# Cross attention with stacked score rows and turned probabilities in a perceiver layer

**Trace summary.** One profiled execution on the slowest core, in us unless ns is written; L12 is line 12 of the kernel. 1 busy time (PEld: TensorE's weight loads), 2 busy tenths in 40 slices (PEclk: granted clock), 3 DMA queues, 4 the chain that ended last, 5 costly groups with the idle time before them and its releaser, 6 DMA issues.

```text
span 308.1 us, 6793 instructions
## 1 busy us (share of the span) xinstructions
PE 260.5 (85%) x2633; PEld 209.8 (68%) x2633; DVE 184.2 (60%) x451; ACT 149.5 (49%) x330; POOL 44.1 (14%) x71
## 2 busy tenths in 40 slices
PE   2699999787798878867685995999999999998970
PEld 2556766455676656656374794989999998887850
DVE  3899976898879799897644307543555633220011
ACT  1328988945545545553357433454664432443210
POOL 3897400000301220130230000000000000000000
PEclk9799999889969979995699565799999999999996
DMA  7759008344000000000000392069400000000002
GB/s 233 145 181 365 2 7 269 118 157 138 1 2 2 1 2 3 0 2 0 0 2 2 116 338 94 2 228 318 138 2 2 2 3 0 2 3 2 2 5 72
DMA packets 18070, 22.82 MB, mean 74 GB/s; under 512 B 3353, under 2 KB 15729, under 8 KB 18033
## 3 DMA queue, kind: packets, MB, share of 16 engines
q1 hardware_dynamic: 18034, 22.31, 22.1%
HBM read 21.79 MB, written 0.52 MB: 72 GB/s over the span
## 4 chain that ended last, share of the span: by engine, by line
PE 64%; DVE 19%; issue 5%; ACT 4%; POOL 4%; DMA 1%; PEldq 1%; PEld 0%; DVEq 0%; ACTq 0%; POOLq 0%
PE ps L924 14%; PE ps L909 11%; PE ps L781 5%; PE ps L875 4%; PE ps L606 3%; PE ps L617 3%; DVE qbd_lo L1312 3%; PE ps L957 3%; PE ps L662 3%; DVE nmax L1269 3%; PE ps L640 2%; PE ps L649 2%; DVE pT_lo L1274 2%; PE ps L805 2%; DVE wp L1248 1%
## 5 line engine op out<-in xcount | busy, mean ns | idle before, releaser
L924 PE MATMUL ps<-wp,hidden 128*128 128x256 f32 (+1 forms) x192 | 50.4, 392 | 1.9 <-issue 1.9
L1146 ACT ACTIVATE hidden<-ps,biasT 128x128 f32<-128x128 f32 x96 | 27.5, 369 | 31.0 <-PE ps L909 31.0
L1471 DVE CAST yp<-y 128x256 f16<-128x256 f32 x12 | 3.5, 294 | 62.3 <-ACT y L1155 62.3
L909 PE MATMUL ps<-xg,wp 128*128 128x128 f16 x576 | 39.6, 222 | 0.0
L909 PEld LDWEIGHTS ps<-xg,wp 128*128 128x128 f16 (+1 forms) x576 | 35.9, 100 | 4.6
L924 PEld LDWEIGHTS ps<-wp,hidden 128*128 128x128 f32 x192 | 33.3, 190 | 5.4 <-issue 2.5
L1045 ACT ACTIVATE prob<-ps,nmax 128x256 f32<-128x256 f32 x64 | 27.1, 479 | 18.9 <-DVE nmax L1269 18.9
L1269 DVE TENSOR_REDUCE nmax<-ps 128x2 f32<-128x512 f32 x32 | 22.0, 687 | 9.2 <-PE ps L651 8.8
L1274 DVE TENSOR_TENSOR pT_lo<-ps,pT_hi 128x512 f16<-128x512 f32 x32 | 21.9, 683 | 2.0 <-ACT pT_hi L1053 1.8
L662 PE MATMUL ps<-ident,prob 128*128 128x128 f32 x128 | 22.8, 307 | 0.0
L1053 ACT CAST pT_hi<-ps 128x512 f16<-128x512 f32 x32 | 19.0, 595 | 4.2 <-PE ps L662 4.1
(11 more groups left out here) (207 smaller groups left out, 562.1 us busy)
## 6 DMA issues: line engine op xcount, KB each, us to landing
stage<-in_L_ffn_w_dram SPq DMA_DIRECT2D x8, 1024.0 KB, 5.5
wp<-in_L_ffn_w_dram SPq DMA_DIRECT2D x8, 1024.0 KB, 8.4
ctx_ring<-in_ctx_dram SPq DMA_DIRECT2D x4, 512.0 KB, 4.7
stage<-in_L_ffn_rw_dram SPq DMA_DIRECT2D x1, 1024.0 KB, 5.8
xs<-in_x_dram SPq DMA_DIRECT2D x1, 512.0 KB, 4.0
out_dram<-xn SPq DMA_DIRECT2D x4, 128.0 KB, 2.1
wraw<-in_L_xattn_q_w_dram SPq DMA_DIRECT2D x1, 256.0 KB, 4.3
wraw<-in_L_xattn_k_w_dram SPq DMA_DIRECT2D x1, 256.0 KB, 4.5
```

Of the source, the lines that this page charges most:

```text
L909: m = pe.matmul(ps[:, 2 + half, i * P:(i + 1) * P], weights(expert(b), wl, dc * HID + hc * P, P), xg[:, b % 2, xl, dc, :], start=(n == 0), ...
L924: m = pe.matmul(ps[:, 4, 0:D], hidden32[:, b % 2, hc, :], second_weights(expert(b), hc), start=(hc == 0), stop=(hc == HC - 1))
L1146: m = act.activation(hidden32[:, b % 2, 4 * half + i, :], ps[:, 2 + half, i * P:(i + 1) * P], ACT.Silu, bias=bias, scale=1 / WSCALE)
```

**Old kernel.**

| quantity | value |
|---|---|
| median of 3 runs | 310.68 us (309.69 to 311.08) |
| the profiled execution | 309.8 us, its span 308.1 us |
| PE busy | 260.5 us, 85% |
| PEld busy | 209.8 us, 68% |
| DVE busy | 184.2 us, 60% |
| ACT busy | 149.5 us, 49% |
| POOL busy | 44.1 us, 14% |
| transfers | 22.82 MB in 18070 packets |

**Reference program.**

```
x = x + cross_attention(layernorm(x), ctx, mask)    # x (8,64,256), ctx (8,256,256), 16 heads of 16
x = x + self_attention(layernorm(x))                # 8 heads of 32, q, k, v by low rank U V
x = x + moe(layernorm(x))                           # router 256->1024->8, top 2 of 8 experts, 256->1024->256

def cross_attention(h, c, mask):
    q, k, v = h @ q_w.T + q_b, c @ k_w.T + k_b, c @ v_w.T + v_b     # split into heads
    scores = where(mask > 0, -inf, q k^T / sqrt(16))
    return softmax(scores) v
```

**Patch.** A step of cross attention becomes one pair of heads of one tile (two batch elements), and rows are tokens. The parts of the queries (high, low, high) and of the keys (high, high, low) are stacked along the contraction: three parts x 16 rows for each of two batch elements, plus two rows for the mask, in all 98 rows, so that one product gives a head's scores. The stacks are made by transfers to DRAM and back. The scores are formed twice: plainly, for the maxima, 12 steps ahead, and turned, with keys on the rows, starting from a product that brings in the maxima. ACT takes the exponential of the turned scores and casts the high part; POOL forms the low part. Self attention multiplies heads of 32 rows directly, without the copies with zeros. The order of the loads at the start and the steps at which the first expert weights are split change too. The router and the experts keep their code, apart from bank numbers.

```diff
+    NS = NT * PER
+    LEAD = 12
+    STACK = 3 * XD
+    ROWS = 2 * STACK + 2
+    SPLIT_AT = (20, 23, 26)
     ROUTER_AT = (1, 1, 1, 1, 1, 1, 1, 1)
     TAIL = NT - 1
     EXTRA = 2 * NTOK // P - 1
...
+            def stack_keys(n):
+                for l, part, out, stored_l in ((0, kT_hi, k_hi_out, k_hi_stored), (1, kT_lo, k_lo_out, k_lo_stored)):
+                    sp.wait_ge(out, DC * (n + 1))
+                    sp.dma_start(k_d[l, n].rearrange("(c p) m -> p c m", p=P), part[:, n % 2]).then_inc(stored_l, 16)
+                for l, stored_l in ((0, k_hi_stored), (1, k_lo_stored)):
+                    sp.wait_ge(stored_l, 16 * (n + 1))
+                    src = k_d[l, n].rearrange("(h d) (j m) -> d h j m", d=XD, j=2)
+                    for i in ((0, 1), (2,))[l]:
+                        for j in range(2):
+                            r = STACK * j + XD * i
+                            sp.dma_start(kstack[r:r + XD, :, n, :], src[:, :, j, :]).then_inc(in_k[n], 16)
+            def stack_queries():
+                for l, part, out in ((0, qh, q_hi_out), (1, ql, q_lo_out)):
+                    sp.wait_ge(out, DC)
+                    sp.dma_start(q_d[l].rearrange("(c p) n -> p c n", p=P), part[:, :, :]).then_inc(q_stored, 16)
+                sp.wait_ge(q_stored, 32)
+                for i, l in enumerate((0, 1, 0)):
+                    src = q_d[l].rearrange("(h d) (j n) -> d h j n", d=XD, j=2)
+                    for j in range(2):
+                        r = STACK * j + XD * i
+                        sp.dma_start(qstack[r:r + XD, :, j].rearrange("d h q t -> d h (q t)"),
+                                     src[:, :, j, :]).then_inc(in_q, 16)
+            load_weight(1, k_w)
             for a, r in ((q_b, 0), (k_b, DC)):
                 sp.dma_start(brow[r:r + DC, :], a.rearrange("(c p) -> c p", p=P)).then_inc(in_brow, 16)
...
+            load_context(0)
+            load_weight(2, v_w)
+            load_weight(0, q_w)
+            sp.dma_start(xs[:, :, :], x.rearrange("(t b) s d -> (b s) t d", b=2)).then_inc(in_x, 16)
...
+            load_context(2)
+            sp.wait_ge(mask_ready, 1)
+            sp.dma_start(mask_d.rearrange("j (t m) -> (j t) m", t=NT), mask16[:, :]).then_inc(mask_stored, 16)
+            sp.wait_ge(zeroed, 2)
+            for j in range(2):
+                r = 2 * STACK + j
+                sp.dma_start(qstack[r:r + 1, :, j].rearrange("o h q t -> o h (q t)"),
+                             qconst[:, :].unsqueeze(1).broadcast_to([1, XH, NT * SQ])).then_inc(in_const_rows, 16)
+            sp.wait_ge(mask_stored, 16)
+            for j in range(2):
+                r = 2 * STACK + j
+                sp.dma_start(kstack[r:r + 1].rearrange("o h t m -> o h (t m)"),
+                             mask_d[j:j + 1].unsqueeze(1).broadcast_to([1, XH, NT * SK])).then_inc(in_const_rows, 16)
+            stack_keys(0)
+            sp.wait_ge(ct_done, 4)
+            load_context(3)
+            stack_queries()
+            first_layer(0)
+            stack_keys(1)
+            first_layer(1)
+            stack_keys(2)
+            stack_keys(3)
+            first_layer(2)
...
+            def probs_low(s):
+                pool.wait_ge(p_hi_ready, s + 1)
+                if s >= 3:
+                    pool.wait_ge(pv_done, s - 2)
+                pool.tensor_tensor(p_lo[:, s % 3, :], prob[:, s % 3, :], p_hi[:, s % 4, :], ALU.subtract).then_inc(p_lo_ready, 1)
...
+            def queries(t, h):
+                return qstack[0:ROWS, h, :, :, t].rearrange("r j q -> r (j q)")
+            def scores(s):
+                t, u = divmod(s, PER)
+                if s == 0:
+                    pe.wait_ge(consts, CONSTS)
+                    pe.wait_ge(in_q, 6 * 16)
+                    pe.wait_ge(in_const_rows, 4 * 16)
+                    pe.wait_ge(q_hi_out, DC)
+                    pe.wait_ge(q_lo_out, DC)
+                if u == 0:
+                    pe.wait_ge(in_k[t], 6 * 16)
+                wait_place_free(pe, score_place(s))
+                bank = place_bank(score_place(s))
+                for i in range(2):
+                    m = pe.matmul(ps[:, bank, i * SK:(i + 1) * SK], queries(t, 2 * u + i), kstack[0:ROWS, 2 * u + i, t, :],
+                                  start=True, stop=True)
                 m.then_inc(sc_done, 1)
-            def turn_probs(h):
-                pe.wait_ge(exp_ready, h + 1)
-                if h >= 2:
-                    pe.wait_ge(pt_lo_out, h - 1)
-                else:
+            def turn_maxima(t):
+                place = t * (PER + 1) + PER
+                wait_place_free(pe, place)
+                pe.wait_ge(max_parts, t + 1)
+                pe.transpose(ps[0:2 * XH, place_bank(place), 0:P // 2].bitcast(F16),
+                             nmax_parts[:, t % 2].rearrange("p l h -> p (l h)"), ident16[:, :]).then_inc(max_turned, 1)
+            def turned_scores(s):
+                t, u = divmod(s, PER)
+                if u == 0:
+                    pe.wait_ge(max_rows, t + 1)
+                if s == 0:
                     pe.wait_ge(v_lo_out, 8)
-                for kt in range(2):
-                    for i in range(2):
-                        m = pe.transpose(ps[:, 4 + h % 2, (2 * kt + i) * P:(2 * kt + i + 1) * P],
-                                         prob[:, h % 4, i, kt * P:(kt + 1) * P], ident[:, :])
-                m.then_inc(pt_done, 1)
-            def times_values(h):
-                b, c = divmod(h // 2, DC)
-                if h == 0:
-                    pe.wait_ge(m_out, 1)
-                elif h % HB == 0:
-                    pe.wait_ge(on_ready, b)
-                pe.wait_ge(pt_lo_out, h + 1)
+                if s >= 2:
+                    pe.wait_ge(exp_ready, s - 1)
                 for i in range(2):
-                    o = c * PAIRS + 2 * (h % 2) + i
-                    dst = ps[:, 6, o * 2 * VW:(o + 1) * 2 * VW]
+                    dst = ps[:, 4 + s % 2, 2 * i * P:(2 * i + 2) * P]
+                    pe.matmul(dst, select_head[:, 2 * u + i, :], nmax_rows[:, t % 2, :].unsqueeze(1).broadcast_to([P, 2, P]),
+                              start=True, stop=False, skip_group_check=True)
+                    for kt in range(2):
+                        m = pe.matmul(dst[:, kt * P:(kt + 1) * P],
+                                      kstack[0:ROWS, 2 * u + i, t, kt * P:(kt + 1) * P], queries(t, 2 * u + i),
+                                      start=False, stop=(kt == 1), skip_group_check=True)
+                m.then_inc(st_done, 1)
+            def times_values(s):
+                t, u = divmod(s, PER)
+                half, v = divmod(u, PER // 2)
+                if s == 0:
+                    pe.wait_ge(ct_lo_out, 8)
+                if t and v == 0:
+                    pe.wait_ge(on_ready, 2 * (t - 1) + half + 1)
+                pe.wait_ge(p_hi_ready, s + 1)
+                pe.wait_ge(p_lo_ready, s + 1)
+                for i in range(2):
+                    dst = ps[:, half, (2 * v + i) * 2 * VW:(2 * v + i + 1) * 2 * VW]
                     n = 0
                     for kt in range(2):
-                        vh = v_hi[:, 2 * b + kt, 2 * o:2 * o + 2, :]
-                        vl = v_lo[:, 2 * b + kt, 2 * o:2 * o + 2, :]
-                        for lhs, rhs in ((pT_lo, vh), (pT_hi, vl), (pT_hi, vh)):
-                            m = pe.matmul(dst, lhs[:, h % 4, kt, i, :], rhs, start=(n == 0), stop=(n == 5))
+                        cols = slice((2 * i + kt) * P, (2 * i + kt + 1) * P)
+                        vh = v_hi[:, 4 * t + kt:4 * t + kt + 3:2, 2 * u + i, :]
+                        vl = v_lo[:, 4 * t + kt:4 * t + kt + 3:2, 2 * u + i, :]
+                        for lhs, rhs in ((p_lo[:, s % 3, cols], vh), (p_hi[:, s % 4, cols], vl), (p_hi[:, s % 4, cols], vh)):
+                            m = pe.matmul(dst, lhs, rhs, start=(n == 0), stop=(n == 5))
                             n += 1
                 m.then_inc(pv_done, 1)
...
-            def shift_heads(t, src):
-                for j in range(2):
-                    for h2 in range(2):
-                        rhs = src(j)
-                        dst = ps[64 * j:64 * j + 64, 7, 0:D].rearrange(
-                            "q (o h d) -> q o h d", h=2, d=rhs.shape[-1])[:, :, h2, :]
-                        m = pe.matmul(dst, ident[:, 64 * h2:64 * h2 + 64], rhs, start=True, stop=True)
-                return m
-            def shift_cross(t):
-                pe.wait_ge(on_ready, 2 * t + 2)
-                if t:
-                    pe.wait_ge(x2_ready, t)
-                shift_heads(t, lambda j: on[:, 2 * t + j, :, :]).then_inc(sh_done, 1)
...
+                for r in range(4):
+                    m2, h2 = divmod(r, 2)
+                    rows = slice(DH * r, DH * (r + 1))
+                    if m2:
+                        pe.wait_ge(ssc_bank, 2 * t + h2 + 1)
+                    for c in range(DC):
```

(202 more changed lines are left out.)

800 lines of the change are left out of this document (341 added, 459 removed).

**Outcome.** The kernel now needs 3.5% more time.

The kernel became slower: a median of 322.3 us (320.4 to 326.5) against 310.9 us (309.7 to 311.8), a ratio of 1.035 with an interval of 1.027 to 1.043. The profiled executions took 323.4 and 309.8 us, with spans of 321.7 and 308.1 us. The run of 326.5 us was in a slower state of the chip, and the ratio is formed without it.

What follows compares the result with a forecast made beforehand. The prediction took DVE to bound the cross attention steps, with PE close behind. It summed 310.7 - 15 (steps) - 4 (start) + 6 (detour and maxima) - 3 (last tile) = 295 us, range 282 to 308.

Steps and rivals of the forecast that it cites:

- DVE as the bound of the steps: Cross attention, 32 steps of 3.0 us: DVE bounds them, busy for 35.48 of 40 us, with PE close behind at 34.09 us.
- No engine needs over 2.1 us; I expect 2.5 us a step.: Cross attention after the change: at most 2.1 us of work per engine, 2.5 us a step with waits of four engines.
- 15 us of forecast gain: Cross attention: 32 steps at 2.5 us take 80 us, 15 us gained.
- Prices of instructions: Each cross attention step: maxima 0.69 us on DVE, exponential and cast about 0.65 us each on ACT, POOL's low parts 1.4 us.
- The start: Before cross attention: 4 us gained and 6 us lost.
- the detour through DRAM and the maxima: Start: keys' and queries' way through DRAM and twelve maxima ahead, 8 us partly overlapping the projections, 6 us lost.
- earlier loads: Start: POOL's 2.75 us on the chain go and context comes earlier, 4 us gained.
- The last tile: Last tile's self attention, on the path: it loses its DVE copies, 3 us gained.
- The way to the other side: Cross attention: exponential, cast, POOL, values chain exceeds two steps; 3.1 us a step, ending at 315 us; slower given 0.13.

**Why the prediction was wrong.**

Forecast were 295 us, faster; measured were 322.3 us against 310.9 us, slower by 3.5%. **The main cause: the first product of probabilities and values came 19.3 us later than before (70.5 against 51.2 us), mostly because the maxima of twelve steps and what they wait for stand ahead of it, and the 32 steps of cross attention, which were to repay it, became only 3.1 us shorter (92.7 against 95.8 us), because the engines stand still between steps for a tile's self attention: eight steps with it take 27.2 and 30.8 us, against 27.0 and 26.0 us before, though eight steps without it took 14.5 us.**

**What bounds the kernel.** The forecast took DVE as the bound of the steps, since it was busy for 35.5 of 40 us. That was the step that failed first. The change did take that work away: over the 32 steps DVE's busy time fell from 82.7 to 58.3 us. Where self attention is interleaved, a step went from 3.1 to 3.4 us all the same. A chain of dependent pieces (normalise, turn, project, split, score, exponential, turn, split, values, normalise, turn) crosses PE, ACT, DVE and POOL, and each engine, working in program order, stands still for it between two steps. With the self attention taken out of the steps and done behind them, it took 18.2 us a tile alone, and the 32 steps fell to 57.9 us. That it paced the steps before the change as well is not shown. The Trainium skill, PSUM — Partial Sum Buffer, section "Engine vs sequencer instructions", says that the queues of ScalarE, VectorE and GpSimd are strictly first in, first out, and that products on TensorE run in program order; the trace agrees: PE waited 13.0 of the 75 us from 88 to 163 us for the normalised tiles, with scores for later steps behind that wait in the program that did not need them.

**"No engine needs over 2.1 us; I expect 2.5 us a step."** The sum of work was sound: after the change PE, the busiest engine, worked for 2.0 us a step, and without the self attention a step took 1.8 us. Adding the work of self attention to each engine, and 20% for waits, was the step that failed: the waits were 0.9 us a step and not 0.4, since latency and not work was the price; measured were 2.9 us a step, and 15 us of forecast gain became 3.

**Prices of instructions.** These held: maxima 0.69 us, exponential and cast 0.60 and 0.62 us where 0.65 was said, POOL's low parts 1.31 us where 1.4 was said.

**The start.** Forecast was a net loss of 2 us (6 lost by the detour through DRAM and the maxima, 4 gained by earlier loads); it was 19.3. Two terms were too small. Twelve plain scores with their maxima stand ahead of the first turned scores, and some ahead of the last projection of values on PE. With the first weights loaded behind the keys the first values product came at 66.2 us; with all plain scores and maxima left out besides, it came 13.8 us earlier, at 52.4 us, 1.2 us later than before the change. And the keys' store, 2.1 us for a transfer of that size when nothing stands before it, took 9.3 us behind the queries' gathers and 1 MB of weights; with four buffers for the keys instead of two, so that the last keys need not wait for it, the kernel took 317.5 us instead of 322.3, and the first values product came at 64.3 us. The two parts are coupled, as the maxima ahead wait in DVE's order for the same keys; how much of the 13.8 us is their own work and how much this wait stays open.

**The last tile.** Forecast were 3 us gained by the copies with zeros that fall away; from the last values product to the first product of the experts it was 0.4 us (47.2 to 46.8). The self attention of this tile did become 2.1 us shorter from its first turn to its second (19.9 to 17.8 us), but the pieces ahead of it and behind it became longer.

**The way to the other side.** The forecast named 315 us at 3.1 us a step, with POOL's low parts on the chain as the cause. The pace was 2.9 us over all steps and 3.4 us in those with self attention, but taking the low parts from POOL did not mend it: with them back on DVE the 32 steps took 93.6 us and the kernel 323.3 us.

What stays open: how much of a tile's 27.2 and 30.8 us is the lower clock of PE (0.61 granted against 0.88 before). The granted clock fell where PE had become idler (49.4 us busy of 75 against 58.3 of 72). It is not needed to explain the steps, as these took 1.8 us at 0.76 once the self attention was gone, and 1.8 us at 0.97 in the first ten, but no run held the clock while the self attention stayed.

**What to carry to other kernels.**

Where two chains are interleaved by hand, time each of them alone before pricing a cut in the work of one: here eight steps took 14.5 us, a tile's self attention 18.2 us, and both interleaved 27.2 and 30.8 us. The time from one instance of a line to the next in the interleaved trace does not tell this, as it holds the steps between as well. A pass that has to run ahead (here the maxima) costs its whole lead at the start, and whatever it waits for in program order becomes part of that lead. A small transfer on which a buffer hangs belongs in front of the large ones that nobody needs yet, or needs a buffer of its own.

**What the runs showed of the hardware.**

- DVE's normalisation of a 128x256 tile took 1.23 us with POOL's low parts beside it and 0.41 us without. A DVE instruction on 16 columns, the second part of the maxima, took 1.11 us in that stretch and ended within 0.03 us of POOL's instruction; without POOL's low parts its group took 0.18 us in the mean. So here the wait went by the length of the other's instruction and not by the 16 columns. The Trainium skill, SBUF — State Buffer, section "SBUF: two separate sides", says that GpSimd and DVE, when its instruction runs in a two-port mode or has two inputs in SBUF, share one pair of ports by an exclusive lock, held for the whole instruction; the trace agrees, as the instruction of 1.11 us has two inputs in SBUF.
  The timelines of DVE and POOL after the change, from 96 to 99 us (start, duration, what); POOL's two instructions end at 98.29 us:

```profile
97.21 1.11 DVE L1353 SCALAR_TENSOR_TENSOR nmax_parts<-nmax,nmax_parts 128x16 f16<-128x16 f32 x1
...
95.99 2.30 POOL L557 TENSOR_TENSOR onehot<-prob,onehotT 128x512 f16<-128x512 f32 x2 [3.30 <-ACT onehotT L1150]
```

- Gathers that read the same 512 bytes of DRAM for every row landed in 20.7 us, where gathers of the same size from different rows landed in 5.8 us. The DMA engines were busy for 0.19 of a stretch of the former and for 0.97 of one of the latter; why is not shown.
